# Expert stages of a macaron transformer block: an up-projection ahead, split transfers, other banks, spread key loads, last tile last

## The diff under test

In the first feed-forward stage the up-projection of chunk 2, slot 0 (`AHEAD`) is done before the experts instead of after them. The first expert's rows are loaded in three transfers, the last expert's outputs are stored in three, and the last chunk's rows of the result are written in two. Between the shared network's last down-projection and the first expert stand 12 matmuls that nobody reads. ScalarE and GpSimd split an expert's up weights in two operations each instead of one, and those of the first expert are split before the exponential of the combine weights; VectorE takes the first rows ahead of the combine weights. The up products use the PSUM banks 0, 1, 2, 3, 7, 1 and the down products 0, 2, 1, 3, 7; each up tile waits for its own count of copied outputs, and the first half of them for two of the three groups of rows. The loads of attention's keys and biases go one behind the rows of each of the experts 2 to 6 (counted from 0). At the end the last tile is combined after the last addition of the shared network. The diff is cut to its core.

```diff
+    ring = lambda n, q: (q + 2 * (n >= NCH // 2)) % HS
+    hcols = lambda n, q: slice(ring(n, q) * CHUNK, (ring(n, q) + 1) * CHUNK)
...
+    STORED = 1 + 16 * (E - 1 + len(TG))
...
-    EOB = (7, 3, 0, 1, 2)
+    EUB = (0, 1, 2, 3, 7, 1)
+    EOB = (0, 2, 1, 3, 7)
+    OUT_FIRST = (1, 3, 3, 4, 5, 5)
...
+    AHEAD = (NCH // 2, 0)
+    K_LATE = 1 if alone else 0
...
-        load_rows(sp, 0)
+        for g, (s0, ns) in enumerate(TG):
+            sp.dma_start(XE[:, s0:s0 + ns, :], xbuf[s0 * P:(s0 + ns) * P, :].rearrange("(s p) d -> p s d", p=P)
+                         ).then_inc(s_xe_first[g], 16)
...
-    def sync_experts(sp, after_second):
+    def sync_experts(sp, behind_rows):
         def next_expert(e):
             sp.wait_ge(s_etp, 3 * e + 3)
             load_rows(sp, e + 1)
-            sp.wait_ge(s_ewu_hi, e + 1)
-            sp.wait_ge(s_ewu_lo, e + 1)
+            if isinstance(e, int) and e in behind_rows:
+                behind_rows[e](sp)
+            sp.wait_ge(s_ewu_hi, KD * (e + 1))
+            sp.wait_ge(s_ewu_lo, KD * (e + 1))
             load_up(sp, e + 1)
             sp.wait_ge(s_ewd_hi, e + 1)
             sp.wait_ge(s_ewd_lo, e + 1)
             load_down(sp, e + 1)
 
-        next_expert(0)
-        after_second(sp)
-        with sp.Fori(1, E - 1) as e:
+        for e in range(len(behind_rows) + 1):
+            next_expert(e)
+        with sp.Fori(len(behind_rows) + 1, E - 1) as e:
             next_expert(e)
...
-        for t0, t1 in ((0, NT // 2), (NT // 2, NT - CT), (NT - CT, NT)):
+        for t0, t1 in ((0, NT // 2), (NT // 2, NT - CT), (NT - CT, NT - 1), (NT - 1, NT)):
             sp.wait_ge(s_comb, 2 * t1)
-            if t1 == NT:
+            if t1 > NT - CT:
                 sp.wait_ge(s_y, NCH)
             sp.dma_start(dst[:, t0:t1, :], X[:, t0:t1, :]).then_inc(s_out, 16)
-        sp.wait_ge(s_out, 48)
+        sp.wait_ge(s_out, 64)
...
-        pool_down_lo(pool, 0, slice(None))
-        ln.inverse_root(nc.gpsimd, C, 2)
+        for j in range(3):
+            pool_down_lo(pool, 0, slice(2 * j, 2 * j + 2))
         pool_up_lo(pool, 2, 2, slice(None))
         pool.wait_ge(s_fill, 32)
-        for c in range(NCH):
+        pool_scatter(pool, 0, range(1))
+        ln.inverse_root(nc.gpsimd, C, 2)
+        pool_scatter(pool, 0, range(1, TOP_K * CT))
+        ln.inverse_root(nc.gpsimd, C, 3)
+        for c in range(1, NCH):
             pool_scatter(pool, c, range(TOP_K * CT))
-            if c == 0:
-                ln.inverse_root(nc.gpsimd, C, 3)
...
         def weights_up(e):
-            pool.wait_ge(s_ewu_hi, e + 1)
-            sub_rounded(nc.gpsimd, WU.lo[:], raw_wu[:], WU.hi[:]).then_inc(s_ewu_lo, 1)
+            for k in range(KD):
+                pool.wait_ge(s_ewu_hi, KD * e + k + 1)
+                sub_rounded(nc.gpsimd, WU.lo[:, k], raw_wu[:, k], WU.hi[:, k]).then_inc(s_ewu_lo, 1)
...
     def act_experts(act):
         act_hhi(act, 1, NJ - 1)
+        if alone:
+            act_silu(act, *AHEAD)
+        def weights_up(e, k):
+            act.wait_ge(s_ewu, 64 * (e + 1))
+            act.wait_ge(s_eup, 1 + 6 * e)
+            split_hi(WU.hi[:, k], raw_wu[:, k]).then_inc(s_ewu_hi, 1)
+
+        for k in range(KD):
+            weights_up(0, k)
         act.wait_ge(s_slot, 1 + 5 * NCH)
         nc.scalar.activation(GAP[:], GAP[:], ACT.Exp).then_inc(s_exp, 1)
 
         nc.scalar.activation(SILU0[:], C.zeros[:, 0:1], ACT.Silu)
-
-        def weights_up(e):
-            act.wait_ge(s_ewu, 64 * (e + 1))
-            act.wait_ge(s_eup, 1 + 6 * e)
-            split_hi(WU.hi[:], raw_wu[:]).then_inc(s_ewu_hi, 1)
+        if alone:
+            act_hhi(act, *AHEAD)
...
-        def outs(e):
+            if not last:
+                for k in range(KD):
+                    weights_up(e + 1, k)
+
+        def outs(e, groups):
 
             act.wait_ge(s_ybuf, 1 + 16 * e)
-            for s in range(ST):
-                act.wait_ge(s_edn, 1 + ST * e + s + 1)
-                nc.scalar.activation(OE[:, s, :], bank(EOB[s], D), ACT.Copy).then_inc(s_eo, 1)
-            act.wait_ge(s_eo, 3 + ST * (e + 1))
-            act.dma_start(ybuf[bass.ds(e * CAP, CAP), :].rearrange("(s p) d -> p s d", p=P), OE[:]).then_inc(s_ybuf, 16)
-
-        weights_up(0)
+            for s0, ns in groups:
+                for s in range(s0, s0 + ns):
+                    act.wait_ge(s_edn, 1 + ST * e + s + 1)
+                    nc.scalar.activation(OE[:, s, :], bank(EOB[s], D), ACT.Copy).then_inc(s_eo, 1)
+                act.wait_ge(s_eo, ST * (e + 1) + s0 + ns)
+                act.dma_start(ybuf[bass.ds(e * CAP + s0 * P, ns * P), :].rearrange("(s p) d -> p s d", p=P),
+                              OE[:, s0:s0 + ns, :]).then_inc(s_ybuf, 16)
+
         rows(0)
         act.wait_ge(s_tail, 1)
         with act.Fori(0, E - 1) as e:
-            hidden(e)
-            weights_up(e + 1)
+            hidden(e, False)
             rows(e + 1)
-            outs(e)
-        hidden(E - 1)
-        outs(E - 1)
+            outs(e, [(0, ST)])
+        hidden(E - 1, True)
+        outs(E - 1, TG)
         act.wait_ge(s_edn, 1 + ST * E)
...
     def dve_experts(dve):
         dve_hlo(dve, 1, NJ - 1)
+        if alone:
+            dve_prod(dve, *AHEAD)
         dve_y(dve, 1)
 
...
+        if alone:
+            dve_hlo(dve, *AHEAD)
+        rows(0)
         gap = GAP[:].rearrange("p c a -> p (c a)")
         inv = LG[:].rearrange("p a e -> p (a e)")[:, 0:NT]
         dve.wait_ge(s_exp, 1)
...
             dve_y(dve, NCH - 1)
 
-        after(dve, lambda: combine((NT - 4, NT - 3)), last_rows, last_y)
+        def end():
+            combine((NT - 2,))
+            last_y(NT - 1)
+            combine((NT - 1,), True)
+
+        after(dve, lambda: combine((NT - 4, NT - 3)), last_rows, last_y, end)
...
     def pe_experts(pe):
+        if alone:
+            pe_up(pe, *AHEAD)
         for q in range(NJ - 2, NJ):
             pe_down(pe, 1, q)
-
-        def transposes(e):
-            pe.wait_ge(s_xe, 16 * (e + 1))
+        pe.wait_ge(s_prod, 2 * NJ)
+        pe_unread(pe, 3, 12)
+
+        def transposes(e, first=False):
+            if not first:
+                pe.wait_ge(s_xe, 16 * e)
             pe.wait_ge(s_ext_lo, 1 + 3 * e)
             for g, (s0, ns) in enumerate(TG):
+                if first:
+                    pe.wait_ge(s_xe_first[g], 16)
                 for s in range(ns):
                     for k in range(KD):
                         at = (4 + g) * CHUNK + s * D + k * P
...
         def up(e):
-            pe.wait_ge(s_ewu_lo, e + 1)
-            pe.wait_ge(s_ext_lo, 1 + 3 * e + 3)
-            for z, (col, m, b) in enumerate([(0, P, 0), (P, P, 1), (2 * P, 64 + IR, 2),
-                                             (0, P, 3), (P, P, 0), (2 * P, 64 + IR, 1)]):
+            pe.wait_ge(s_ewu_lo, KD * (e + 1))
+            for z, b in enumerate(EUB):
+                col, m = ((0, P), (P, P), (2 * P, 64 + IR))[z % 3]
                 h = z // 3
 
-                pe.wait_ge(s_eprod, 1 + 4 * e + (1 if z >= 4 else 0))
-                if z < 3:
-                    pe.wait_ge(s_eo, 3 + ST * e - 2 + z)
+                pe.wait_ge(s_eprod, 1 + 4 * e + (1 if z == 5 else 0))
+                pe.wait_ge(s_eo, ST * e + OUT_FIRST[z])
+                pe.wait_ge(s_ext_lo, 1 + 3 * e + (2, 3)[h])
                 for k in range(KD):
                     ins = matmul3(nc, bank(b, HALF, m), pair(WU, slice(None), k, slice(col, col + m)),
                                   pair(XET, slice(None), k, slice(h * HALF, (h + 1) * HALF)), k == 0, k == KD - 1)
...
-        pe.wait_ge(s_prod, 2 * NJ)
+        pe.wait_ge(s_prod, 2 * NJ + K_LATE)
         pe.wait_ge(s_y, 2)
         pe.wait_ge(s_slot, 1 + 5 * NCH)
-        transposes(0)
+        transposes(0, True)
         with pe.Fori(0, E - 1) as e:
             up(e)
             transposes(e + 1)
             down(e)
         up(E - 1)
         down(E - 1)
-        pe.wait_ge(s_eo, 3 + ST * E)
+        pe.wait_ge(s_eo, ST * (E + 1))
         pe.wait_ge(s_eprod, 1 + 4 * E)
...
     def pe_late(pe, between):
-        for k in range(2 * NJ):
+        for k in range(K_LATE, 2 * NJ):
             pe_slot(pe, 2 * NJ + k)
...
-    def sync_early(sp):
-        for j in range(HG):
-            load_k(sp, 0, j)
+    def sync_biases(sp):
         for z, name in enumerate(("L0_attn_bq", "L0_attn_bk", "L0_attn_bv")):
             sp.dma_start(BROW[z * NH:(z + 1) * NH, :], io[name].rearrange("(h p) -> h p", p=P)).then_inc(s_bias, 16)
         sp.dma_start(BO[:], io["L0_attn_bo"][None, :].broadcast_to([P, D])).then_inc(s_bo_in, 16)
+
+    sync_behind_rows = {1 + j: (lambda sp, j=j: load_k(sp, 0, j)) for j in range(HG)}
+    sync_behind_rows[1 + HG] = sync_biases
...
-                f2.dve_late(dve, {}, 7, lambda dve, rows, last_rows, last_y: (last_rows(), last_y()))
+                f2.dve_late(dve, {}, 7, lambda dve, rows, last_rows, last_y, end: end())
```

(99 more changed lines are left out.)

## The computation

```python
x = x + 0.5 * ffn(layernorm(x))
x = x + attention(layernorm(x))      # 8 sequences of 256, 16 heads of 128, causal, biases
x = x + 0.5 * ffn(layernorm(x))

def ffn(x):                          # T = 2048, D = 256, E = 8, K = 2, I = 176, J = 704
    top, sel = top_k(x @ router, K)
    cw = softmax(top)
    C = ceil(T * K / E * 1.25)       # 640 rows for each expert
    buf[e, pos] = x[tok]             # rows scattered by expert, those past C dropped
    gate, up = split(buf @ w_up_gate)
    out_buf = (silu(gate) * up) @ w_down
    routed = sum_k cw[:, k] * out_buf[sel[:, k], pos[:, k]]
    g, u = split(x @ shared_w_up_gate)
    return routed + (silu(g) * u) @ shared_w_down
```

## The kernel as it stood

| | before |
|---|---|
| median of 3 runs | 1037.15 us |
| profiled execution, its own time | 1038.44 us |
| its span in the trace | 1036.5 us |
| TensorE (PE) busy | 976.9 us, 94% |
| VectorE (DVE) busy | 682.0 us, 66% |
| ScalarE (ACT) busy | 602.2 us, 58% |
| GpSimd (POOL) busy | 391.1 us, 38% |
| mean granted TensorE clock | 0.984 |
| HBM traffic | 43.43 MB read, 26.21 MB written |

### Its profile

The page is one execution under the profiler, slowest core; times in us unless marked ns, Lnnn a source line. Parts: engine busy times, 40 slices in busy tenths (PEclk is TensorE's granted clock), DMA queues, the critical chain, the costliest instruction groups (busy, mean ns, idle before and its releaser), DMA issues. The chain is left out here.

```text
span 1036.5 us, 21955 instructions
## 1 busy us (share of the span) xinstructions
PE 976.9 (94%) x6711; PEld 894.7 (86%) x6711; DVE 682.0 (66%) x1969; ACT 602.2 (58%) x1502; POOL 391.1 (38%) x427
## 2 busy tenths in 40 slices
PE   8996999997999999999999999999989999899996
PEld 7886898886998998999889889989978888799885
DVE  6854454787676676776777676776766865545365
ACT  4234665356766766757657657657667742567521
POOL 2873552772511332211323102412113565223274
PEclk9998999999999999999999999999999999899998
DMA  9624663322111111101111101110131112365334
GB/s 332 200 102 126 190 183 122 89 70 93 51 42 42 40 44 41 61 1 40 41 42 61 40 1 41 61 42 0 41 98 31 34 67 77 97 198 166 115 103 142
DMA packets 81566, 87.30 MB, mean 84 GB/s; under 512 B 15008, under 2 KB 66896, under 8 KB 81488
## 3 DMA queue, kind: packets, MB, share of 16 engines
q1 hardware_dynamic: 64848, 59.17, 18.3%
q0 software_dynamic: 6144, 16.79, 5.1%
q10 hardware_dynamic: 10496, 10.49, 2.9%
HBM read 43.43 MB, written 26.21 MB: 67 GB/s over the span
## 5 line engine op out<-in xcount | busy, mean ns | idle before, releaser
L1536 POOL TENSOR_SCALAR at_weights<-at_weights,at_rsum 128x128 f32<-128x128 f32 (+1 forms) x128 | 96.7, 767 | 394.1 <-DVE at_rsum L1804 394.1
L1672 ACT ACTIVATE at_weights<-at_weights,at_neg_max 128x128 f32<-128x128 f32 (+1 forms) x256 | 113.9, 450 | 3.8 <-DVE at_neg_max L1797 2.8
L1808 DVE SCALAR_TENSOR_TENSOR at_headT_lo<-ps,at_bias,at_headT_hi 128x512 fp32r<-128x512 f32 x64 | 48.0, 750 | 82.2 <-ACT at_headT_hi L1710 82.2
L490 ACT ACTIVATE f_silu<-ps 128x512 f32<-128x512 f32 (+1 forms) x48 | 28.6, 596 | 115.3 <-PE ps L127 115.2
L693 POOL DMA_INDIRECT f_gathered<-expert_out,f_gather_ix_all x64 | 69.1, 1079 | 36.8 <-issue 19.1
L125 PE MATMUL ps<-xT_hi,at_wq_hi 128*128 (+1 forms) x256 | 73.1, 285 | 6.5 <-DVE at_k L1808 3.8
L1667 ACT ACTIVATE at_weightsT_hi<-ps 128x384 fp32r<-128x384 f32 x128 | 55.9, 490 | 40.0 <-PE ps L2079 39.7
L647 POOL DMA_INDIRECT expert_in<-f_xn,f_scatter_ix x64 | 65.9, 1030 | 29.9 <-issue 18.7
L999 DVE TENSOR_TENSOR f_prod<-f_silu,ps 128x320 f32<-128x320 f32 x64 | 31.3, 489 | 66.5 <-PE ps L127 38.2
L125 PE MATMUL ps<-at_wo_hi,at_headT_hi 128*128 128x256 f32 x256 | 73.0, 285 | 0.0
L127 PE MATMUL ps<-at_wo_hi,at_headT_lo 128*128 128x256 f32 x256 | 72.2, 282 | 0.0
(11 more groups left out here) (206 smaller groups left out, 3529.3 us busy)
## 6 DMA issues: line engine op xcount, KB each, us to landing
f_ex_rows<-expert_in SPq DMA_DIRECT2D x16, 640.0 KB, 4.4
expert_out<-f_ex_out ACTq DMA_DIRECT2D x16, 640.0 KB, 4.6
at_xT_pair_hi<-xT_hi SPq DMA_DIRECT2D x16, 512.0 KB, 3.1
at_xT_pair_lo<-xT_lo SPq DMA_DIRECT2D x16, 512.0 KB, 3.9
expert_in<-zeros SPq DMA_DIRECT2D x2, 2560.0 KB, 19.7
f_raw_wu<-in_L_ffn_w_up_gate SPq DMA_DIRECT2D x32, 128.0 KB, 3.0
x<-in_L_attn_x SPq DMA_DIRECT2D x4, 512.0 KB, 7.4
f_raw_wd<-in_L_ffn_w_down SPq DMA_DIRECT2D x16, 128.0 KB, 2.0
```

The source lines that it names most:

```text
L490: nc.scalar.activation(SG[0:m, q % 2, :], bank(2 * (q % 2), p=m), ACT.Silu).then_inc(s_sg, 1)
L1536: nc.gpsimd.tensor_scalar(PR[:, u, 0, cols], PR[:, u, 0, cols], RS[:, u, 0, t:t + 1], None, ALU.mult).then_inc(s_norm[0], 1)
L1672: nc.scalar.activation(PR[:, u, b, cols], PR[:, u, b, cols], ACT.Exp, bias=NM[:, u, b, t:t + 1], scale=-1.0, accum_out=SUM[:, b, t:t + 1]) ...
L1808: nc.vector.scalar_tensor_tensor(out=lo, in0=bank(b), scalar=bias, in1=hi.bitcast(F32), op0=ALU.add, op1=ALU.subtract).then_inc(s_pr_lo, 1)
```

## Measured

The edit saved 0.82% of the run time.

| | before | after |
|---|---|---|
| median | 1037.86 us, 5 runs (1036.98 to 1041.26) | 1030.18 us, 5 runs (1027.71 to 1032.55) |
| ratio, 95% interval | | 0.9918 (0.9901 to 0.9934) |
| profiled execution, its own time | 1038.44 us | 1032.55 us |
| its span | 1036.5 us | 1030.8 us |

The account below looks back on a forecast made before the run. The prediction took TensorE, busy 94% of the span, to bound the kernel. Its terms, 5 + 2.5 + 4 + 2 + 1.5 = 15 us, gave 1022 us, between 1014 and 1031.

Parts of the forecast that it names:

- Between experts: At expert changes, TensorE's 13 waits (5.9 us) for ScalarE's output copies shrink with the new banks; 5 us back.
- The way to slower: Split up-weights' low part comes later than the copy it replaces: 0.5 us more per 14 expert changes, 1044 us; chance slower 0.04.
- Spread key loads: Spreading eight attention loads ahead of an expert's rows and weights ends a 2.2 us wait and low clock behind it: 2.5 us.
- The first start: First expert stage's start: up-projection ahead, rows in three pieces, VectorE's rows earlier and filler matmuls shorten waits; 4 us.
- The second start: Start of the second FFN's expert stage, which has no projection ahead: 2 us gained.
- The filler matmuls: At the expert stages' start, twelve matmuls, over 2 us, should recover some of the clock, 0.50 there; counted within the starts.
- The end: After the last gather, only one tile's two combines follow and the last output is a quarter of the size: 1.5 us.

Follow-up runs that it names:

- run 15: Not a follow-up run: in "up products run 15 in 2 us", "run" is a verb, meaning 15 of the first expert's up products in 2 us at full clock.

## Looking back

### Why the prediction was right in direction and twice too large

The forecast was 1022 us, 15 us less than before, from five terms: 5 us between experts, 2.5 for the spread key loads, 4 and 2 for the two starts of the expert stages, 1.5 for the end. The kernel took 1030.18 us, 7.7 us less, and 0.8 us below the 1031 us that the forecast gave as its upper end.

The main cause of the measured gain is where it was said to be. In the profiled executions the two expert stages, up to the start of their gathers, are 14.9 us shorter together. The main cause of the missing half is a step that the sum left unsaid, and that failed: that everything outside the change keeps its duration. Attention's code is the same, but its middle rounds take 74.6 us instead of 73.3, five times, 6.3 us in all.

That those 6.3 us come from the place of ScalarE's attention loop in its program is shown. The change puts eight instructions more ahead of the loop. With eight idle waits put ahead of the loop in the old kernel, and nothing else changed, the rounds also took 74.6 us, and the kernel 1043.70 us against 1037.78. With twelve such waits in the changed kernel the rounds took 72.9 us and the kernel 1021.47 us. That this comes so near to the forecast of 1022 is in part luck: its five rounds are 2.4 us shorter than those of the kernel before the change, which no term had counted. The profile shows the cost as a ScalarE idle time of 1.2 to 1.4 us per round, with no releaser, at about instruction 468 of its program, in a loop that begins at 461; with the loop beginning at 473 it is gone.

The terms one by one:

- **Between experts, forecast 5 us.** From one expert's transposes to the next one's takes 9.94 us instead of 10.28, 14 times, 4.6 us. (One of the seven changes in each stage also stands inside the starts below, so these terms overlap by 0.7 us.) The step held in size, and in its cause for two thirds: with the old banks put back into the changed kernel an expert took 10.17 us, and the kernel 2.3 us more. The way to slower that the forecast feared, that the up weights' low parts come too late once they are split in two operations, did not come about: no wait of TensorE for them stands in the trace of the changed kernel.
- **Spread key loads, forecast 2.5 us.** From the second expert to the third it takes 9.92 us instead of 12.59; less the 0.33 us of every expert, that is 2.3 us. The low clock behind the old wait (0.57 between 108 and 112 us) is gone too, which gives another 0.6 us up to the fourth expert, so 3.0 us in all. No run put the loads back alone; that the spreading did it rests on the wait for the rows, 2.2 us before and gone after.
- **The first start, forecast 4 us.** It gave 2.2 us by the start of the second expert. Here the forecast failed in size. It overlooked that the change also put GpSimd's inverse root for chunk 2 behind the first scatter. TensorE waited 2.9 us for those rows instead of 1.2, and its granted clock was 0.53 between 38 and 42 us, nearly all of it the lower of its two levels. With the root put back ahead of the scatters the clock stayed at 1.00, the second expert started 4.6 us earlier than before the change, and the kernel took 1027.17 us.
- **The second start, forecast 2 us.** It gave 2.6 us, from 0.7 us ahead to 3.3.
- **The filler matmuls were to recover some clock.** They do: without them the clock fell to 0.50 again between 86 and 90 us, and the second expert started 1.8 us later in the first stage and 0.3 us later in the second, counted from the end of the shared network's last matmul, although they themselves hold the first transposes up by 1.0 us. The kernel without them took 1.8 us more, which is within the spread of the runs. The twelve stand in the trace as 24 matmuls of 2.7 us in all, against the forecast's "over 2 us". At full clock the first expert's up products run 15 in 2 us; the 19 that the forecast set against 9 were in part shorter ones.
- **The end, forecast 1.5 us.** In the profiled executions nothing of it reached the end of the span. From the last gather's start to VectorE's last instruction it took 4.8 us instead of 5.5; the last addition now waits 0.35 us for TensorE. The wait for the last transfer is 1.5 us instead of 2.6. But the kernel's closing wait for TensorE's queue took 3.8 us instead of 1.9 (2.2 in the run with the root ahead of the scatters), and the span ended 5.9 us behind VectorE's last instruction instead of 5.1. Why this wait grew stays open.
- **Not counted at all: the store of the last expert's outputs in three pieces.** From that expert's last up tile to the first gather it took 7.5 us instead of 8.8 in both stages, 1.3 us each. That the two expert stages gave 14.9 us, so near to the 15 us forecast for the whole, is therefore in part luck: these 2.6 us stand in for what the first start and the end did not give.

Two smaller losses are not explained by the change. The gathers of the second stage took 1.0 us longer in the profiled execution, with the same instructions. And behind a 2.0 us wait of TensorE at 772 us the granted clock was 0.50 in the changed kernel, where behind the same wait it was 1.00 in the kernel before. Of the five experiments' executions it was 1.00 in four and 0.52 in the one without the filler. The offset shrank by 1.4 us there. That this clock differs from execution to execution of one kernel would fit the spread of the changed kernel's runs (1027.71 to 1032.55), but no second profile of the same kernel shows it.

### What to carry to other kernels

Where a gain is missing, lay the start of the same instructions in both traces side by side, also through code that the change does not touch: here one table showed that 8.0 us were lost between the two expert stages, whose middle, attention, the change does not touch. An idle time without a releaser at the head of a hardware loop is looked for among the loads of instructions in the same stretch, and is tested by putting a few idle waits ahead of the loop, and any change that adds instructions to an engine should be compared at more than one such position before its parts are judged. And work moved on a helper engine (here a 1.1 us root behind one scatter) is priced at the wait it makes on the engine that bounds the kernel, with the clock that this wait costs.

### What the hardware showed that was not expected

- Eight idle waits on ScalarE, about 140 us ahead of a loop's first round, cost 5.9 us. In the changed kernel, moving the loop by 12 more instructions saves 8.7 us, and of 24 loads of instructions over five rounds one is left.
- Behind TensorE's wait for chunk 2's rows, early in the kernel, the granted clock stayed at 1.00 in the three executions in which that wait was 1.2, 1.2 and 1.5 us, and fell below 0.9 in the four in which it was 2.1, 2.1, 2.9 and 2.9 us. Yet behind the 2.0 us wait at 772 us it fell in only two of the seven.
- The unread matmuls held real work up by 1.0 us in each stage. With the clock that they kept, the second expert still started 1.8 us earlier in the first stage and 0.3 us in the second.
